# Attention residual and the 512 transform's two butterfly levels moved from VectorE to GpSimd in a decoder layer

**Profiler page.** The page is one execution under the profiler, slowest core; times in us unless marked ns, Lnnn a source line. Parts: engine busy times, 40 slices in busy tenths (PEclk is TensorE's granted clock), DMA queues, the critical chain, the costliest instruction groups (busy, mean ns, idle before and its releaser), DMA issues.

```text
span 270.0 us, 4136 instructions; the slowest of 8 cores (263.3 to 270.0 us)
## 1 busy us (share of the span) xinstructions
PE 227.3 (84%) x1674; PEld 157.1 (58%) x1674; DVE 172.8 (64%) x270; ACT 152.1 (56%) x168; POOL 20.8 (8%) x24
## 2 busy tenths in 40 slices
PE   6699999999908938925989899999999887999591
PEld 6488885688804426503557554599745543699440
DVE  2071737636836598823999979976647767945724
ACT  0002956956480945731776698489796553373820
POOL 0025007610000010000000000000001000000001
PEclk9988888889875977975999999999999999999888
DMA  6999999204999501992000000000001100000002
GB/s 134 297 343 336 329 338 362 91 17 120 136 130 415 178 0 43 173 121 22 2 2 2 0 2 2 0 1 2 2 2 40 41 0 0 2 0 2 0 0 78
DMA packets 9961, 25.44 MB, mean 94 GB/s; under 512 B 1228, under 2 KB 5196, under 8 KB 8024
## 3 DMA queue, kind: packets, MB, share of 16 engines
q1 hardware_dynamic: 9944, 25.19, 34.1%
HBM read 22.50 MB, written 2.62 MB: 93 GB/s over the span
## 4 chain that ended last, share of the span: by engine, by line
PE 52%; DVE 19%; DMA 13%; ACT 8%; issue 3%; SPq 3%; POOLq 0%; POOL 0%; DVEq 0%; ACTq 0%
PE psum L527 13%; DMA w_mem<-q_dram 10%; PE psum L659 7%; PE psum L688 7%; PE psum L554 6%; DVE mneg L1045 5%; PE psum L577 4%; DMA w_mem<-in_L_attn_Wk 3%; DVE ffn_mem L1126 3%; PE psum L729 3%; ACT ffn_mem L874 3%; ACT ffn_mem L737 2%; PE psum L595 2%; PE psum L609 2%; SPq L461 2%
## 5 line engine op out<-in xcount | busy, mean ns | idle before, releaser
L1045 DVE TENSOR_REDUCE mneg<-psum 128x4 f32<-128x1024 f32 x32 | 37.7, 1216 | 19.2 <-PE psum L577 19.1
L577 PE MATMUL psum<-kst,w_mem 96*128 96x256 bf16 x128 | 21.0, 310 | 16.9 <-DMA w_mem<-q_dram 15.6
L740 ACT ACTIVATE prob<-psum 128x1024 f32<-128x1024 f32 x32 | 32.0, 1022 | 5.7 <-PE psum L595 3.9
L737 ACT ACTIVATE ffn_mem<-psum 128x1024 f32<-128x1024 f32 (+3 forms) x28 | 28.0, 1025 | 10.0 <-PE psum L646 3.4
L527 PE MATMUL psum<-x_mem,w_mem 128*128 128x256 f32 x96 | 26.0, 437 | 3.8 <-DMA w_mem<-in_L_attn_Wk 3.8
L577 PEld LDWEIGHTS psum<-kst,w_mem 96*128 96x128 bf16 x128 | 12.9, 109 | 25.2 <-DMA w_mem<-q_dram 16.3
L527 PEld LDWEIGHTS psum<-x_mem,w_mem 128*128 128x128 f32 x96 | 20.9, 221 | 8.0 <-DMA w_mem<-in_L_attn_Wk 3.0
L527 PE MATMUL psum<-OT,w_mem 128*128 128x256 f32 x96 | 25.0, 420 | 0.0
L527 PEld LDWEIGHTS psum<-OT,w_mem 128*128 128x128 f32 x96 | 20.0, 213 | 3.6 <-issue 0.6
L609 PE MATMUL psum<-prob,vpad 128*32 128x128 f32 x512 | 19.8, 282 | 0.9 <-ACT prob L740 0.5
L595 PE MATMUL psum<-w_mem,kst 98*128 98x512 bf16 x64 | 18.3, 389 | 2.6 <-DVE mneg L1045 1.3
(11 more groups left out here) (145 smaller groups left out, 354.8 us busy)
## 6 DMA issues: line engine op xcount, KB each, us to landing
ffn_mem<-in_L_ffn_w_gate SPq DMA_DIRECT2D x4, 1024.0 KB, 15.4
up_mem<-in_L_ffn_w_up SPq DMA_DIRECT2D x4, 1024.0 KB, 20.7
up_mem<-in_L_ffn_w_down SPq DMA_DIRECT2D x4, 1024.0 KB, 8.5
w_mem<-q_dram SPq DMA_DIRECT2D x12, 256.0 KB, 9.0
w_mem<-in_L_attn_Wk SPq DMA_DIRECT2D x4, 256.0 KB, 6.8
w_mem<-in_L_attn_Wv SPq DMA_DIRECT2D x1, 1024.0 KB, 11.7
w_mem<-in_L_attn_Wq SPq DMA_DIRECT2D x1, 1024.0 KB, 10.0
w_mem<-in_L_attn_Wo SPq DMA_DIRECT2D x1, 1024.0 KB, 21.6
```

The costliest lines, as they stand in the source:

```text
L577: last = mm(region(u, i)[:, h * T:(h + 1) * T], qst[n][0:KR, GQ * g + h, t * P:(t + 1) * P], kst[0:KR, n, g, :], start=True, stop=True)
L737: return nc.scalar.activation(dst, src, ACT.Copy)
L740: return nc.scalar.activation(dst, src, ACT.Exp, **kw)
L1045: nc.vector.tensor_reduce(mneg[:, i % 2, GQ * g:GQ * (g + 1)], region(u, i).rearrange("p (h t) -> p h t", h=GQ), AX_X, ALU.max, negate=Tru ...
```

**Old kernel.**

| what | before |
|---|---|
| time, median of 3 runs | 269.94 us (269.41 to 270.46) |
| the profiled execution | 272.27 us, span of its slowest core 270.0 us |
| TensorE busy (matmul) | 227.3 us (84%) |
| VectorE busy | 172.8 us (64%) |
| ScalarE busy | 152.1 us (56%) |
| GpSimd busy | 20.8 us (8%) |
| residual add on VectorE (L1066), 4 times | 1.09 to 1.12 us each |
| one butterfly operation on VectorE (L1087, L1092), 16 times | 0.41 to 0.43 us each |
| tile 3's butterflies on VectorE | 217.98 to 219.53 us |
| TensorE idle between 131 and 151 us, five waits (0.18 + 0.67 + 0.37 + 0.26 + 0.67) | 2.15 us |

**Computes.**

```python
x = layernorm(x + linear_attention(x))           # cumsum of phi(k) * v, times phi(q)
x = layernorm(x + cross_attention(x, ctx))       # 32 query heads, 8 kv heads, head size 16
x = layernorm(x + ffn(x))

def h_bitlinear(x, w):                           # int8 activations, ternary weights
    return act_quant(fwht(x)) @ weight_quant(w).T
ffn = h_bitlinear(silu(h_bitlinear(x, w_gate)) * h_bitlinear(x, w_up), w_down)
```

**Modification.**

`s_out` is split: VectorE still scales the attention's output into `att`, GpSimd adds the residual into `r2`. `d_had` goes to GpSimd as it stands. VectorE waits for `r2_made` of the tile before it writes `att` again, and GpSimd for `y2_made` before it writes an `r2` buffer again. `d_had` leaves VectorE's list, and GpSimd's list becomes the one below.

```diff
-            "pool": """x_prep@0 x_prep@1 s_copy@0 s_copy@1 x_o.1@0 x_o.1@1 d_ln@0 d_ln@1 c_dn@0 d_ln@2 c_dn@1 d_ln@3
+            "pool": """x_prep@0 x_prep@1 s_copy@0 s_copy@1 x_o.1@0 x_o.1@1 s_out@0 d_ln@0 d_had@0 s_out@1 d_ln@1 d_had@1 c_dn@0 s_out@2 d_ln@2 d_had@2 c_dn@1 s_out@3 d_ln@3 d_had@3
                 c_dn@3 c_dn@2""",
...
+                    after(dve, r2_made, i - 1)
                     nc.vector.tensor_tensor(att[:, :].rearrange("p (h d) -> p h d", h=NH), o[:, :, 0:HD],
...
-                    after(dve, norm_step, i, 2)
-                    split = "p (c a d) -> p c a d"
-                    nc.vector.tensor_tensor(r2[:, i % 2, :].rearrange(split, c=DC, d=HD), att[:, :].rearrange(split, c=DC, d=HD),
-                                            by_head(n, t), ALU.add).then_inc(r2_made.sem, 1)
...
+                def s_out(self, i):
+
+                    n, t = divmod(i, LT)
+                    after(pool, norm_step, i)
+                    if i >= 2:
+                        after(pool, y2_made[i % 2], i // 2 - 1)
+                    split = "p (c a d) -> p c a d"
+                    nc.gpsimd.tensor_tensor(r2[:, i % 2, :].rearrange(split, c=DC, d=HD), att[:, :].rearrange(split, c=DC, d=HD),
+                                            by_head(n, t), ALU.add).then_inc(r2_made.sem, 1)
+
+                def d_had(self, i):
+
+                    p, r = i % 2, i // 2
+                    pool.wait_ge(tern_made, QUARTERS)
+                    after(pool, y2_made[p], r)
+                    y = y2[:, p, :].rearrange("p (c t) -> p c t", c=DC)
+                    for j, op in enumerate((ALU.add, ALU.subtract)):
+                        nc.gpsimd.tensor_tensor(hb1[p][:, 2 * j:2 * j + 2, :], y[:, 0:2, :], y[:, 2:4, :], op)\
+                            .then_inc(had4[p].sem, 1)
+                    after(pool, had4[p], r, 2)
+                    a, b = (v[p].rearrange("p (a two) t -> p a two t", two=2) for v in (hb1, hb2))
+                    for j, op in enumerate((ALU.add, ALU.subtract)):
+                        nc.gpsimd.tensor_tensor(b[:, :, j, :], a[:, :, 0, :], a[:, :, 1, :], op).then_inc(had4[p].sem, 1)
```

More of the change, by code:

```diff
@@ L226, in decoder_layer @@
                 s_max.7@1 t_quarter.2.0@0 s_mT@1 s_max.0@2 s_max.1@2 s_max.2@2 s_max.3@2 s_max.4@2 s_out@0 s_max.5@2
-                s_max.6@2 s_max.7@2 d_ln@0 s_mT@2 s_max.0@3 d_norm@0 d_had@0 s_max.1@3 s_max.2@3 t_quarter.2.1@0
-                s_out@1 d_hx@0 s_max.3@3 d_qx@0 d_ln@1 s_max.4@3 s_max.5@3 d_norm@1 s_max.6@3 d_had@1 c_up.0@0 d_hx@1
+                s_max.6@2 s_max.7@2 d_ln@0 s_mT@2 s_max.0@3 d_norm@0 s_max.1@3 s_max.2@3 t_quarter.2.1@0
+                s_out@1 d_hx@0 s_max.3@3 d_qx@0 d_ln@1 s_max.4@3 s_max.5@3 d_norm@1 s_max.6@3 c_up.0@0 d_hx@1
                 c_up.1@0 d_qx@1 c_fly.0@0 c_fly.1@0 c_fly.2@0 c_fly.3@0 c_up.0@1 t_quarter.2.2@0 t_quarter.2.3@0
                 c_up.1@1 c_H.0@0 c_H.1@0 c_qd@0 s_max.7@3 s_out@2 s_mT@3 c_H.0@1 c_H.1@1 c_qd@1 c_dn@0 c_norm@0
-                d_ln@2 d_norm@2 d_had@2 c_dn@1 c_norm@1 d_hx@2 d_qx@2 s_out@3 d_ln@3 d_norm@3 d_had@3 c_up.0@2 d_hx@3
+                d_ln@2 d_norm@2 c_dn@1 c_norm@1 d_hx@2 d_qx@2 s_out@3 d_ln@3 d_norm@3 c_up.0@2 d_hx@3
                 d_qx@3 c_up.1@2 c_fly.0@2 c_up.0@3 c_fly.1@2 c_up.1@3 c_fly.2@2 c_fly.3@2 c_H.0@3 c_H.1@3 c_H.0@2
                 c_H.1@2 c_qd@3 c_qd@2 c_dn@3 c_norm@3 c_dn@2 c_norm@2""",
-            "pool": """x_prep@0 x_prep@1 s_copy@0 s_copy@1 x_o.1@0 x_o.1@1 d_ln@0 d_ln@1 c_dn@0 d_ln@2 c_dn@1 d_ln@3
+            "pool": """x_prep@0 x_prep@1 s_copy@0 s_copy@1 x_o.1@0 x_o.1@1 s_out@0 d_ln@0 d_had@0 s_out@1 d_ln@1 d_had@1 c_dn@0 s_out@2 d_ln@2 d_had@2 c_dn@1 s_out@3 d_ln@3 d_had@3
                 c_dn@3 c_dn@2""",
@@ L963, in steps @@
                             "x_q2": self.x_q2, "s_max": self.s_max, "s_mT": self.s_mT, "s_out": self.s_out,
-                            "d_ln": self.d_ln, "d_norm": self.d_norm, "d_had": self.d_had, "d_hx": self.d_hx,
+                            "d_ln": self.d_ln, "d_norm": self.d_norm, "d_hx": self.d_hx,
                             "d_qx": self.d_qx, "c_up": self.c_up, "c_fly": self.c_fly, "c_H": self.c_H,
@@ L1078, in d_norm @@
                                             ALU.subtract, ALU.mult).then_inc(y2_made[p].sem, 1)
[L1080 to L1092, removed]
                 def d_hx(self, i):
@@ L1176, in steps @@
                     return {"x_prep": self.x_prep, "s_copy": self.s_copy, "x_o": self.x_o,
-                            "d_ln": self.d_ln, "c_dn": self.c_dn}
+                            "s_out": self.s_out, "d_had": self.d_had, "d_ln": self.d_ln, "c_dn": self.c_dn}
                 def x_prep(self, n):
```

**Predicted.** TensorE, 84% busy, was taken to bound most of the kernel, through when each tile's transpose can start. The sum was 269.9 - 1 + 2.2 + 2.4, about 273.5 us, range 270.2 to 277.0.

**Outcome.** Run time went up by 1.4%.

The changed kernel takes 274.31 us (median of 4 runs, 272.60 to 275.13), against 269.87 us (269.41 to 270.46, 4 runs) for the kernel before. By the medians it is slower by 4.4 us. The ratio of 1.0142, with a 95% interval of 1.0090 to 1.0194, is that of two means, 273.74 us of three runs after and 269.90 us of the four before; it stands for 3.8 us (2.4 to 5.2).

A forecast was written before the change was run, and what follows sets the result against it.

The forecast's parts named there:

- 1 us gained in tiles 0 and 1: Tiles 0 and 1: VectorE loses some 5.2 us of work, tile 0's transpose comes later; about 1 us gained.
- 2.2 us lost at tile 2: Tile 2: residual add behind c_dn@0 delays d_ln@2 by 0.9 to 1.8 us; transpose 1 to 3.3 us late, 2.2 counted.
- 2.4 us lost at tile 3: Tile 3: chain without gaps; longer add, butterflies and a handover cost 1.5 to 4 us more, 2.4 counted.
- the start of each transpose: TensorE: engines keep list order, so what counts is when each tile's transpose d_hT can start.
- 2.8 to 4.4 us for the four butterflies: Butterflies (d_had) on GpSimd: estimated 2.8 to 4.4 us for four, against 1.55 on VectorE.
- 1.4 to 2.2 us for the add: Residual add on GpSimd: estimated 1.4 to 2.2 us, against 1.1 on VectorE.
- the way to a faster kernel: GpSimd at faster speed, slack at both transposes, VectorE relief 3 us in tiles 0 and 1: about 268.3 us; faster 0.13.

**Why the prediction was right in its total: two terms held in kind, the one for the first tiles had the wrong sign.**

The forecast was 273.5 us (270.2 to 277.0), slower; the kernel took 274.31 us, against 269.87 before. The sum was made of three terms: 1 us gained in tiles 0 and 1, 2.2 us lost at tile 2, 2.4 us lost at tile 3. By the traces they were 0.3 lost, 1.5 lost and 1.9 lost. That the total came so close is in part luck: the last two terms were 0.7 and 0.5 us too large, which nearly made up for the 1.3 us by which the first was wrong.

**The main cause** is that TensorE, which works off its list in order, waits for GpSimd's butterflies in front of the transposes (L627) of tiles 2 and 3. On every core of both traced executions of the change the transpose of tile 2 comes 1.5 us later after tile 1's (49.93 to 51.44), and that of tile 3 a further 1.9 us later (11.80 to 13.68), with 1.32 and 1.68 us of idle time in front of them that were not there. With tiles 2 and 3 put back on VectorE, both distances are the old ones and the mean span is 0.4 us (-0.1 to 0.9) over the kernel before, where the whole change costs 3.8 us (3.0 to 4.5) on the same chip.

**Where the change acts, and what GpSimd's operations cost.** The forecast took the start of each transpose as what counts, 2.8 to 4.4 us for the four butterflies and 1.4 to 2.2 us for the add. The start of the transposes it was; the butterflies took 2.94 us (204.62 to 207.56) against 1.55 on VectorE, the add 1.52 against 1.10. Both lie at the lower end. That was also the first condition of the way to a faster kernel that the forecast named; the other two did not come true, as tile 3's transpose had no slack and VectorE's relief was nowhere near 3 us. The Trainium skill's "GPSIMD Engine Reference", section "3.1 Elementwise — side-by-side cycle accounting", gives a two-input add on GpSimd as 1.96 times as long as on VectorE (4497 against 2293 ns for 2048 elements). Here the ratio was smaller: 0.73 / 0.42 = 1.7 times for the butterflies of 256 elements, and 1.52 / 1.10 = 1.4 times for the add of 512, which reads one of its inputs with strides.

**Tiles 0 and 1: forecast 1 us gained, and this is the step that failed.** It was argued that VectorE's relief would be worth some of TensorE's 2.15 us of idle time, less what tile 0's longer butterflies cost. VectorE's relief was real, and was given back in the same stretch: from the transpose of the maxima of tile 2's attention (L585) to tile 0's transpose (L627) it took 4.48 us before and takes 5.84 with the butterflies on GpSimd, and 1.19 us of that is TensorE waiting for them. TensorE's rows, before and after:

```profile
138.16 0.27 PE L585 MATMUL psum<-ident,mneg 128*32 128x128 f32 x1 [0.37 <-DVE mneg L1045]
142.65 0.60 PE L627 MATMUL psum<-ident,ffn_mem 128*128 128x128 f32 x4
...
135.42 0.27 PE L585 MATMUL psum<-ident,mneg 128*32 128x128 f32 x1 [0.40 <-DVE mneg L1045]
141.26 0.63 PE L627 MATMUL psum<-ident,ffn_mem 128*128 128x128 f32 x4 [1.19 <-POOL ffn_mem L1213]
```

With the residual add alone moved, it stays at 4.48. From the end of TensorE's last wait for loads to tile 0's transpose the median core went from 18.25 to 18.86 us, a loss of 0.6, and 0.3 came back up to tile 1's (15.32 to 15.00). With the residual add alone moved the first of the two distances was 17.45 us, 0.8 less than before; with the butterflies alone 19.68, 1.4 more; no core of either run lies within the range of the cores before. So the relief was there, and it was tile 0's longer butterflies that were priced too low. Only the second distance can be read closely: kernels with the same code up to tile 0's transpose differ by up to 0.8 us in the first. The term was about 0.3 us lost, not 1 gained; moved for tiles 0 and 1 alone, the work left the time as it was within the noise (+0.4 us, -0.1 to 0.9).

**Tile 2: forecast 2.2 us lost, measured 1.5.** It was said that the residual add stands behind the reciprocal root c_dn@0 in GpSimd's list and so delays d_ln@2, the layer norm's statistics on VectorE, by 0.9 to 1.8 us (its own times give 1.7 for the upper end: 204.3 less 202.65). It did: the add's input was there at 186.80, the add began at 200.46, and d_ln@2 began 1.2 us later, counted from tile 1's transpose. Moving the add ahead of that root gave back 1.2 of the 1.5 us. The longer butterflies brought only 0.3 us more, since they had 1.3 us of room: VectorE's had ended at 206.60, by this row of the kernel before, and the transpose had begun at 207.90.

```profile
205.84 0.76 DVE L1092 TENSOR_TENSOR ffn_mem<-ffn_mem 128x256 f32<-128x256 f32 x2
```

The forecast's 2.2 was the middle of its 1 to 3.3 us; the operations came out at the lower end, and the loss with them.

**Tile 3: forecast 2.4 us lost, measured 1.9.** The chain without room was as forecast: the add and its handover 0.5 us, the butterflies 1.4. With the add alone moved, tile 3's transpose lost 0.5 us; with the butterflies alone, 1.4; the two add up. Here too the forecast, 1.5 to 4 us, held at its lower part.

**What was left out.** Where GpSimd's add of tile 2 ran beside c_norm@0, the last layer norm's scaling of tile 0 on VectorE (L1142, 128 x 512), that took 1.73 us instead of 0.55. The Trainium skill's "SBUF — State Buffer", section "Who interferes with whom", says that VectorE in a 2-port mode and GpSimd share a pair of ports, and that the one that issues second "fully blocks"; a `tensor_scalar` such as this can be in such a mode. The trace agrees in the main: GpSimd's add began 0.07 us earlier (200.46), and c_norm@0 ended at 202.26, 0.28 us after the add's end at 201.98; had all of its 0.55 us run behind the add, it would have been 0.55 after. That the ports are the reason is argued and not tested here. It cost little by itself, since d_ln@2 behind it had to wait for that same add: d_ln@2 began 0.20 us after the add's end, and 0.03 us after it at tile 3, where nothing was in between. With the add alone moved c_norm@0 was as long (1.74 us), and no loss could be measured in the span (-0.3 us, -0.9 to 0.3).

**What stays open.** The traced distances give 0.3 + 1.5 + 1.9 = 3.7 us, against 4.4 by the medians of all runs and 3.8 (2.4 to 5.2) by the means that the ratio rests on. The first of the three is known to some 0.8 us only, and what the clock (below) adds to the slowest core is not measured apart. With tile 2's add placed ahead of the root and tile 3's work back on VectorE the distances are within 0.35 us of the old ones, and the mean span is still 1.4 us (0.5 to 2.3) longer; in the traced execution it is 0.3 us, so most of this lies in executions without a trace.

**What to carry to other kernels.**

Before moving work to an idle engine, ask for each copy of it which in-order list waits for its result and how much room there is ahead of that wait: the same longer operation cost 0.3 us at a transpose with 1.3 us of room and 1.4 us at one with none. Place each moved step in the new engine's list by when its input is there: one root ahead of a 1.5 us add made an engine that had been idle for 44 us hand over late, and swapping the two gave back 1.2 us. Busy time taken off an engine is worth only the start that it brings forward: 8.3 us less on VectorE here went with a slower kernel.

**What the runs showed of the hardware that was not expected.**

The residual add, with one strided input, cost GpSimd about as much per element as the contiguous butterflies (1.52 us for 512 elements, 0.73 for 256), where VectorE took 1.10 us against 0.42. That the layout is what VectorE pays for was not tested.

Around tile 3's transpose, which ran for 0.63 us between waits of 1.68 and 0.78 us, TensorE's granted clock fell from 1.00 to 0.50, from 2.4 to 1.2 GHz. The windows of the profiled core of the changed kernel (us, busy time of PE, PEld, DVE, ACT and POOL, granted clock, DMA share, GB/s) show it:

```profile
219.70:221.40 1.70, 0.03 (x1) 0.06 (x1) 0.42 (x1) 0.00 (x0) 1.45 (x3) 1.00 0.00 0
221.40:222.80 1.40, 0.62 (x5) 0.41 (x5) 0.00 (x0) 0.76 (x2) 0.00 (x0) 0.81 0.00 0
222.80:224.90 2.10, 2.10 (x9) 1.91 (x10) 0.04 (x1) 0.84 (x1) 0.00 (x0) 0.50 0.00 0
```

The eight matmuls of d_hx@3 (L638) then took 2.05 us, against 1.13 in the kernel before:

```profile
221.08 1.13 PE L638 MATMUL psum<-had,ffn_mem 128*128 128x128 f32 x8 [0.78 <-ACT ffn_mem L737]
```

From tile 3's transpose to that of its quantized rows (L646), four of eight cores took 5.77 to 6.18 us and the others 5.26, where all cores had taken 5.23 to 5.24 before. Such longer stretches showed on three to five of the eight cores in every traced kernel with tile 3's butterflies on GpSimd, and on no core of the others.
